# One cross addition per step instead of two in a recurrent network's preactivation

## The diff under test

`pre_cross` becomes one operation over all four chunks. It waits until both halves of `pre_high` are done and signals one semaphore, on which ScalarE waits ahead of either half's tanh, and TensorE where it waited for the second half. The two accumulators `rec_ps` become one buffer of twice the size with two views.

```diff
-        rec_ps = [pb(f"rec_ps{i}", (P, FC // 2, 2, P)) for i in range(2)]
+        rec_both = pb("rec_ps", (P, FC, 2, P))
+        rec_ps = [rec_both[:, hs] for hs in HALVES]
...
-            def pre_cross(n, half):
-
-                dve.wait_ge(pre_part[half], n + 1)
-                v.scalar_tensor_tensor(out=pre[:, HALVES[half]], in0=rec_ps[half][:, :, 1, 0:B],
+            def pre_cross(n):
+
+                for half in range(2):
+                    dve.wait_ge(pre_part[half], n + 1)
+                v.scalar_tensor_tensor(out=pre[:], in0=rec_both[:, :, 1, 0:B],
                                        scalar=first_down[:] if i_is(n, 0) else wh_down,
-                                       in1=pre_hi[:, HALVES[half]], op0=ALU.mult,
-                                       op1=ALU.add).then_inc(pre_ready[half], 1)
+                                       in1=pre_hi[:], op0=ALU.mult, op1=ALU.add).then_inc(pre_ready, 1)
...
                         pre_high(n, 1, s, par)
-                        pre_cross(n, 0)
-                        pre_cross(n, 1)
+                        pre_cross(n)
...
             def step(n, s):
                 for half in range(2):
-                    act.wait_ge(pre_ready[half], n + 1)
+                    act.wait_ge(pre_ready, n + 1)
                     a.activation(h_parts[:, HALVES[half], 0, :], pre[:, HALVES[half]], ACT.Tanh).then_inc(h_hi_ready[half], 1)
...
-                    pe.wait_ge(pre_ready[1], n)
+                    pe.wait_ge(pre_ready, n)
                 cross(1, (0, 1))
```

More of the change, by code:

```diff
@@ L190, in cond_resid_kernel @@
         xw_done, xw_ready = sem("xw_done"), sem("xw_ready")
-        rec_done, pre_part, pre_ready, h_hi_ready, h_ready, h_lo_ready = (
-            [sem(f"{n}{i}") for i in range(2)] for n in ("rec_done", "pre_part", "pre_ready", "h_hi_ready", "h_ready",
-                                                         "h_lo_ready"))
+        rec_done, pre_part, h_hi_ready, h_ready, h_lo_ready = (
+            [sem(f"{n}{i}") for i in range(2)] for n in ("rec_done", "pre_part", "h_hi_ready", "h_ready", "h_lo_ready"))
+        pre_ready = sem("pre_ready")
         y_ready, y_rows_ready = sem("y_ready"), sem("y_rows_ready")
```

## The program it belongs to

```python
def layer0(x, y, w):                       # x: (32, 512, 512), y: (32, 512)
    ys = y / sqrt(512)
    d = rsqrt(einsum('bi,io->bo', ys * ys, w * w) + 1e-8)
    return einsum('bsi,io->bso', x * ys[:, None, :], w) * d[:, None, :]

def layer1(x, h0, Wx, Wh, b):
    xw = einsum('ntd,dh->nth', x, Wx) + b
    def step(h_prev, xw_t):
        h = tanh(xw_t + h_prev @ Wh)       # 512 steps, one after the other
        return h, h
    return swapaxes(scan(step, h0, swapaxes(xw, 0, 1))[1], 0, 1)

x = x + layer0(x, cond, W0)
x = x + layer1(x, cond, Wx, Wh, b)
```

## Where the time went without the edit

| | |
|---|---|
| time, median of 3 runs | 1159.12 us (1158.98 to 1159.14) |
| the profiled execution | 1159.15 us, span 1157.3 us |
| TensorE matmuls | 1142.8 us busy, 99% of the span |
| VectorE | 1027.5 us busy, 89% |
| ScalarE | 750.1 us busy, 65% |
| GpSimd | 610.2 us busy, 53% |
| TensorE's granted clock, mean | 0.999 |
| chain that ended last | TensorE 94%, VectorE 3%, ScalarE 1% |

### Profiler output for the unedited kernel

The page is one execution under the profiler, slowest core; times in us unless marked ns, Lnnn a source line. Parts: engine busy times, 40 slices in busy tenths (PEclk is TensorE's granted clock), DMA queues, the critical chain, the costliest instruction groups (busy, mean ns, idle before and its releaser), DMA issues.

```text
span 1157.3 us, 48677 instructions
## 1 busy us (share of the span) xinstructions
PE 1142.8 (99%) x19684; PEld 762.3 (66%) x19684; DVE 1027.5 (89%) x4427; ACT 750.1 (65%) x2855; POOL 610.2 (53%) x518
## 2 busy tenths in 40 slices
PE   8899999999999999999999999999999999999997
PEld 5566666666666666666666666666666666666664
DVE  7989898998988998998998989989988998998887
ACT  7776666666666666666666666666666666666542
POOL 2475555455555455555455555555565555565420
PEclk9999999999999999999999999999999999999999
DMA  9223323223323223323222323212323212311111
GB/s 206 53 58 75 75 57 75 56 45 70 76 57 75 55 46 70 75 58 75 61 44 67 75 58 75 65 44 62 76 62 71 68 45 58 75 27 32 39 39 38
DMA packets 140192, 73.45 MB, mean 63 GB/s; under 512 B 7232, under 2 KB 138432, under 8 KB 139968
## 3 DMA queue, kind: packets, MB, share of 16 engines
q1 hardware_dynamic: 139040, 70.22, 27.4%
q10 hardware_dynamic: 928, 0.13, 0.1%
HBM read 36.77 MB, written 33.55 MB: 61 GB/s over the span
## 4 chain that ended last, share of the span: by engine, by line
PE 94%; DVE 3%; ACT 1%; issue 1%; DMA 0%; SPq 0%; DVEq 0%; ACTq 0%
PE rec_ps L1233 21%; PE mm_ps L1107 18%; PE mm_ps L1109 18%; PE mm_ps L1108 18%; PE rec_ps L1211 18%; PE mm_ps L1185 1%; DVE pre_hi L790 1%; DMA x_rows<-in_x_dram 0%; ACT h_parts L932 0%; DVE pre L798 0%; SPq L304 0%; DVE x L572 0%; DVE mm_ps L747 0%; ACT wh_hi L986 0%; ACT abs_out L902 0%
## 5 line engine op out<-in xcount | busy, mean ns | idle before, releaser
L932 ACT ACTIVATE h_parts<-pre 128x64 f16<-128x64 f32 x1024 | 253.8, 248 | 387.3 <-DVE pre L798 387.1
L1211 PEld LDWEIGHTS rec_ps<-h_parts,wh_lo 128*128 128x128 f16 x8192 | 278.6, 96 | 127.8 <-ACT h_parts L932 16.0
L1233 PE MATMUL rec_ps<-h_parts,wh_hi 128*128 128x64 f16 x8192 | 320.8, 192 | 0.3 <-issue 0.3
L790 DVE SCALAR_TENSOR_TENSOR pre_hi<-rec_ps,downs,xw 128x64 f32<-128x64 f32 x1022 | 242.9, 279 | 87.2 <-PE rec_ps L1233 77.8
L1211 PE MATMUL rec_ps<-h_parts,wh_lo 128*128 128x32 f16 x8192 | 285.8, 176 | 1.3 <-ACT h_parts L932 0.2
L1233 PEld LDWEIGHTS rec_ps<-h_parts,wh_hi 128*128 128x128 f16 x8192 | 270.0, 97 | 0.4 <-issue 0.4
L807 DVE TENSOR_TENSOR h_parts<-h_ps,h_parts 128x64 f16<-128x64 f32 x1022 | 218.7, 216 | 29.2 <-ACT h_ps L933 5.2
L798 DVE SCALAR_TENSOR_TENSOR pre<-rec_ps,downs,pre_hi 128x64 f32<-128x64 f32 x1022 | 238.3, 275 | 0.0
L351 POOL TENSOR_TENSOR xs<-x_t,ys_unit 128x512 f32<-128x512 f32 x120 | 152.6, 1272 | 146.4 <-ACT x_t L913 146.4
L357 POOL TENSOR_TENSOR xs_lo<-xs,xs_hi 128x512 f16<-128x512 f32 x124 | 143.4, 1158 | 152.5 <-ACT xs_hi L892 152.4
L370 POOL TENSOR_TENSOR x_lo<-x,x_hi 128x512 f16<-128x512 f32 x128 | 148.4, 1159 | 129.3 <-ACT x_hi L920 129.3
(11 more groups left out here) (138 smaller groups left out, 1056.7 us busy)
## 6 DMA issues: line engine op xcount, KB each, us to landing
out_dram<-y_rows SPq DMA_DIRECT2D x252, 128.0 KB, 2.4
x_rows<-in_x_dram SPq DMA_DIRECT2D x124, 256.0 KB, 5.2
x_rows<-in_x_dram SPq DMA_DIRECT2D x8, 128.0 KB, 3.8
w_raw<-in_L_cond_weight_dram SPq DMA_DIRECT2D x8, 128.0 KB, 4.6
wx_raw<-in_L_cond_Wx_dram SPq DMA_DIRECT2D x4, 256.0 KB, 7.1
wh_raw<-in_L_cond_Wh_dram SPq DMA_DIRECT2D x4, 256.0 KB, 9.9
out_dram<-y_rows SPq DMA_DIRECT2D x4, 64.0 KB, 1.7
out_dram<-y_rows SPq DMA_DIRECT2D x6, 32.0 KB, 1.6
```

Source lines behind the costliest of these rows:

```text
L790: v.scalar_tensor_tensor(out=pre_hi[:, HALVES[half]], in0=rec_ps[half][:, :, 0, 0:B], scalar=first_down[:] if i_is(n, 0) else wh_down, in1 ...
L932: a.activation(h_parts[:, HALVES[half], 0, :], pre[:, HALVES[half]], ACT.Tanh).then_inc(h_hi_ready[half], 1)
L1211: mm(rec_ps[half][:, m % 2, 1, 0:B], wh_lo[:, k, cols(m)], h_parts[:, k, 0, :], start=(m % 2 == 0 and k == 0), stop=False, skip_group_chec ...
L1233: last = mm(rec_ps[half][:, m % 2, :, 0:B], wh_hi[:, k, cols(m)], h_parts[:, k, :, :], start=False, stop=(m % 2 == 1 and k == FC - 1), ski ...
```

## A guess before measuring

The ring, grown from 2.06 to 2.24 us, was to overtake TensorE's 2.16 us: 38 us in full blocks, 3 us in the last block and 10 us for late VectorE operations, sum 51 us, giving 1210 us, range 1183 to 1240.

## Timing with the edit

New time over old: 1.078, so slower.

The changed kernel takes 1249.84 us, against 1159.13 us for the kernel before in the same comparison: a ratio of 1.078 (95% interval 1.077 to 1.080), slower by 90.7 us. Its profiled execution has a span of 1247.3 us, 90.0 us more. TensorE's granted clock is the same as before (0.999 on the mean), and TensorE is still busy for 98% of the span and makes up 93% of the chain that ended last.

A forecast was written before the change was run, and what follows sets the result against it.

The forecast's parts named there:

- the width: Joint cross addition on VectorE: 128 columns take about 340 ns, 0.065 us more than one of the two additions before.
- what bounds the kernel: Full blocks: TensorE sets the period at 2.16 us before the change; afterwards the ring of 2.24 us overtakes it.
- the direction: Whole kernel: slower with chance 0.89, same 0.08, faster 0.03.
- the bare ring: Last block, where TensorE waits: a step takes 2.06 us, leaving full blocks about 0.10 us of slack per step.
- the fewer operations on VectorE: One VectorE operation less per step: the shorter total buys nothing, since VectorE's sequence ends at about the same moment.
- the release of the joint addition: After the second pre_high: release takes about 0.03 us, so the joint addition starts 0.11 us later than the first did.
- the main term: Ring beyond TensorE's 2.16 us: 0.08 us in each of 480 steps of the 30 full blocks, 38 us.
- VectorE's late operations: Large late operations run up against the next pre_high in some steps: about 0.02 us a step more, 10 us.
- The way to no slowdown: Joint addition starts as early as before, only 0.065 us longer: ring 2.13 us fits under 2.16, 1160 us; same 0.08.

## Review

### Why the time rose by more than predicted

**The cause.** Each of the 512 time steps is a ring: recurrent matmuls on TensorE, the additions on VectorE, tanh on ScalarE, the next step's matmuls. Before the change this ring took 2.07 us, and TensorE's own work in a full block 2.16 us, so the ring had 0.09 us of room. The change made the ring 2.33 us long, longer than TensorE's work, and the ring now sets the step: 2.339 us on the mean instead of 2.165, 83.8 us over 480 steps, with 6 us more in the first and last blocks. Of the 0.27 us that the ring gained, 0.19 us is the later start of the addition, which must wait for the operation directly in front of it on the same engine, and 0.08 us its greater width (351 against 275 ns). With the joint addition's waits put into the kernel of two additions, the time was 1216.84 us, against 1159; with the wide addition kept but its waits taken away (it then added to the input part and left the high products out), it was 1165.46 us, against 1249.84. So the width by itself almost fits into the room; on top of the waits it costs the other 33 us.

**Right: what bounds the kernel, and the direction.** The prediction read the bare ring of 2.06 us from the last block and TensorE's 2.16 us from the full blocks, and said that the ring would overtake it. Without two of the six product matmuls in a step of the full blocks the changed kernel still took 1248.74 us, while the kernel before fell to 1113.38: the first is set by the ring, the second was set by TensorE. That the fewer operations on VectorE would buy nothing held too, but not for the reason given, that its shorter total ends at about the same moment: with 512 operations fewer its busy time rose from 1027.5 to 1059.6 us, and the last addition of a step ended 0.94 us after the start of the first pre_high, 0.08 us later than before.

**Right: the width.** 340 ns were worked out for 128 columns from the operations of 64 and 256 columns; 351 ns were measured.

**The step that failed: the release of the joint addition.** The prediction let it start 0.03 us after the end of the second pre_high, 0.11 us later than the first addition had started. It took 0.10 to 0.11 us from that end, so the addition started 0.19 us later. The 0.03 us is what one wait costs, and that size was right for VectorE too, although it had been read from VectorE's addition to ScalarE's tanh: at 20 places in the trace of the kernel before, all outside of the steps, an operation of VectorE waits with a single semaphore for the one directly ahead of it, and starts 0.034 to 0.036 us after that has ended. But the change put two waits ahead of one operation. The addition carries one of them; the other, for the second pre_high, stands ahead of it as an instruction of 0.021 us, and from the end of pre_high over this instruction to the addition it takes 0.104 us. The prediction priced the two waits as one. The trace of the kernel before has the price of a second wait too, on one line that ran with two semaphores and later with one (start us, us, engine, line, operation):
```profile
12.21 0.15 DVE L525 TENSOR_SCALAR x_up<-x_exp 128x1 int32<-128x1 int32 x1
12.47 0.29 DVE L537 TENSOR_SCALAR ys_first<-ys_unit,x_up 128x128 f32<-128x128 f32 x1
...
43.19 0.15 DVE L525 TENSOR_SCALAR x_up<-x_exp 128x1 int32<-128x1 int32 x1
43.38 0.29 DVE L537 TENSOR_SCALAR ys_first<-ys_unit,x_up 128x128 f32<-128x128 f32 x1
```
L537 needs L525. The first time a wait instruction of 0.021 us stands between them and L537 starts 0.107 us after the end of L525; the second time it has one wait, and starts 0.036 us after.

Tanh moved by 0.27 us instead of 0.18, and the ring came to 2.33 us instead of 2.24. The room under TensorE made the error grow: only what passes 2.16 us counts, and that went from 0.08 to 0.17 us a step, from 38 to 82 us. An error of 0.08 us in one release, with 0.01 us in the width, doubled the main term, and the 1210 us predicted, 1240 at most, became 1249.84. No run tried the joint addition with a single wait, for instance on one semaphore that both halves count up. An estimate from the figures above: with 0.07 us less in each of 512 steps the changed kernel would take about 1214 us, still slower than before.

**Also off: VectorE's late operations and the first block.** 10 us were set aside for steps in which VectorE's late operations run into the next step's additions, because the low part of h is formed later. The full blocks lie only 0.007 us a step over the bare ring, 3 us in all. The kernel before, with two of its six product matmuls left out, lies 0.005 us over its own ring, so it isn't shown that the change causes even these. The first block, which the prediction left out, cost 2.2 us.

**The way to no slowdown, had the wait been free.** The strongest case against the forecast was that the joint addition starts as early as the first one did and the ring, at 2.13 us, stays under TensorE's work. When the wait was taken away, just that came about: the addition started 0.39 us after the first pre_high, the ring took 2.14 us and the kernel 1165.46 us. So the mechanism was real, and the waits decided that it didn't apply.

**What the rows before could have told.** Two operations of 64 columns of which the second doesn't wait for the first follow each other on VectorE every 0.19 to 0.20 us, though each lasts 0.28 us: the second starts 0.08 us before the first ends. One that waits for the operation directly ahead starts only after that has ended, and the joint addition gave up this overlap in every step: of its later start of 0.19 us, 0.08 us is lost overlap, 0.03 us the release and 0.07 us the second wait's instruction. In the order of before (high part of half 0, high part of half 1, cross part of half 0, cross part of half 1) another operation stood between each producer and its reader, and the first addition started 0.11 us after its producer had ended while the engine worked on the other half. The alternation hid the release; joining the last two operations laid it open, and the second wait with it.

The Trainium skill, page "Perfetto Trace Analysis", section "Optimizing Scalar/DVE Operations", says that where these engines aren't saturated but cause bubbles on others, breaking up instructions may let work complete sooner. The traces here agree, in the reverse direction: VectorE was busy for 89% of the span, and joining two instructions raised the wait of TensorE's weight loads for tanh from 16.0 to 210.1 us and the time by 90.7 us. The Trainium skill, page "VectorE: DVE Perf Modes", section "The DRAIN you can't avoid", has the next operation start only once the pipe is empty, with the exception of one that isn't held back, and reports that a semaphore after each of eight copies cost nothing extra. That an operation may start earlier, the trace bears out: 0.19 to 0.20 us from start to start where the second operation doesn't wait for the first, for operations that last 0.28 us. On the semaphore the measurement differs, and decides: 0.38 us from start to start with the joint addition's waits, and 57.9 us more for the kernel before with these waits added.

### What to carry to other kernels

In a recurrence, read the bare ring from a stretch where no engine's own work fills it, and set it against the busiest engine's work per step: the difference is all the room that a longer path has, and beyond it each step pays in full (here 0.09 us of room, 0.27 us added, 512 steps). Before joining two operations, look at what stands between a producer and its reader on the same engine, and count the waits that the joint operation inherits: alternating two halves hides the release, and one operation fewer can cost more than it saves. Price a second wait by a place in the trace where an operation has two (here 0.10 us after its producer's end instead of 0.03 us).

### What the hardware showed that was not expected

A VectorE operation that waited with one semaphore for the operation directly in front of it started 0.034 to 0.036 us after that had ended, as ScalarE did on VectorE's result (0.034 us). With two semaphores to wait for, and the one that came last in an instruction of its own, it started 0.104 us after (median of 512 steps). Against two operations that don't wait for each other, which overlap by 0.08 us, the two waits cost 0.19 us on operations that last 0.28 us.
